# Masks first on ScalarE's queue, late weights held on SyncE's, and all steps in a new order: an attention and expert layer on eight cores

## The chip, the cores and the metric

The kernel runs on the eight cores of one Trainium2 chip (two dies of four cores). Every core computes two of sixteen sequences with the same program and its own data; nothing passes between cores. The time is the device time of the slowest core, in microseconds (us). A core has TensorE (PE; its weight loads are listed as PEld), VectorE (DVE), ScalarE (ACT), GpSimd (POOL) and SyncE (SP); each runs its own list of instructions in order and waits on semaphores. SyncE and ScalarE start the transfers between memory and the core, each on a queue of its own.

## The reference

For each of 16 sequences of 256 tokens with 256 features (`_xattn`: 16 query heads on 4 key heads of 16 features; `_ffn`: 8 experts, the best 2 taken):

```python
xn = layernorm(x)
Q, K, V = rope(xn @ w_q), rope(ctx @ w_k), ctx @ w_v
scores = where(kv_mask & query_mask, Q @ K.T / 4, lowest)
x = x + softmax(scores) @ V @ w_out
xn = layernorm(x)
x1 = xn + silu(pointwise(causal_conv3(xn)))
rw = softmax over the 2 best of (x1 @ router_w + router_b)
moe = sum_e rw[e] * silu(x1 @ expert_w[e] + expert_b[e]) @ out_w + out_b
h = rmsnorm(x1 + moe) * norm_w
x = x + h + gelu(h @ down_w + down_b) @ up_w + up_b
```

One mask says which keys count, the other which queries; a row without any is made uniform.

## The kernel before

A core's two sequences are four tiles of 128 tokens. **Order of work:** each piece of work is a small function (a step) of one engine, such as `masks`, `rope_q_part(i)` or `experts(n)`. The table `AT` gives each call of a step a beat. Every engine walks through the beats and emits its steps that are due, so the table decides nothing but the order of instructions on each engine. Waits are on semaphores, written inside the steps.

**Start.** SyncE's queue brings, in this order, `x` and `ctx_T` of the first sequence, the same of the second, then the late weights (`w_late`: w_out, pointwise, router, moe_out, down), the expert weights (2 MB), up weights, biases, conv columns and `norm_w`. ScalarE's queue brings the key and value weights, the query weights, the rope tables, and last the key mask (`key_m`, spread over all partitions) and the query mask (`tok_m`, 0.5 KB). GpSimd casts the key mask (`key_cast`) and permutes the key weights; VectorE makes the statistics of the layernorm (`ln1_stats`), the mask columns (`masks`, `key_column`), centres x (`centre`), and does rope. TensorE turns tiles by matmuls with the identity (`x_turn`, `k_turn`, `q_turn`), projects (`kv`, `q_proj`), and does warm-up matmuls on zeros (`FIRST_WARM`, `WARM`), which only serve its clock. ScalarE permutes `w_q` into `w_qp`, copies turned tiles out (`xT`, `kz`, `q_pair`) and splits weights: `w_hi` is the rounded part of an expert weight (`experts_first`, four pieces), and GpSimd makes the rest `w_lo` (`experts_rest`).

**Middle.** A `scores` matmul takes a pair of heads of a tile (32 in all); VectorE takes its row maxima (`maxima`). Negated and turned maxima go back into `q_pair` by a transfer from ScalarE's queue; `scores_T` then computes the shifted scores with the keys on the partitions, ScalarE the exp (`exp_chunk`, 32 of them, tile `probs`), and `values` the product with V.

**End.** Projection, second layernorm, convolution, gate, router; then 16 `experts` chunks of seven matmuls each, silu on ScalarE (tile `raw`), the weighted sum on VectorE (`mix`), output projection, norm, down, gelu, up and the store. ScalarE's exp and tanh need another table of functions than silu, and gelu a third; each change is an ACT_TABLE_LOAD.

Of the kernel before, what the change touches and what calls it, by code (L numbers as in the profile page):

```python
# [51 lines left out]
WARM = (3, 3, 5, 5, 17)  # L52
# [6 lines left out]
for _name, _size in W_SIZES:  # L59
# [21 lines left out]
    "bias_row": (36, 37),  # L81
    "store": (229, 231, 234, 238),
    "root1": (18, 33),
    "wk_permute": (13,),
    "q_rest": (27, 42, 72, 76),
    "key_cast": (11,),
    "qry_column": (13,),
    "fills": (14,),
    "bias_terms": (35,),
    "late_rest": (60,),  # L90
    "experts_rest": (37, 39, 44, 47, 50, 52, 55, 58),
    "root2": (96, 126, 147, 177),
    "route_gap": (128, 149, 182, 204),
    "routing": (131, 151, 183, 205),
    "root3": (200, 202, 221, 227),
    "residual": (208, 209, 224, 230),
    "ident_first": (7,),
    "wq_permute": (9, 10),
    "x_first": (17, 34, 42, 50),
    "k_first": (22, 57),  # L100
    "q_first": (26, 41, 70, 74),
    "k_pack0": (28, 29, 65, 73),
    "q_pack": (31, 33, 47, 48, 78, 79, 81, 84),
    "max_rows": (54, 82, 99, 115),
# [3 lines left out]
    "o_copy": (76, 108, 127, 159),
    "on_first": (90, 118, 139, 169),
    "z_taps": (112, 133, 161, 184),  # L110
    "gate_tanh": (120, 142, 171, 195),
    "u_first": (124, 145, 175, 196),
    "route_tanh": (130, 150, 183, 204),
    "expert_silu": (132, 139, 151, 154, 156, 164, 165, 176, 178, 186, 187, 190, 205, 208, 211, 215),
    "mix_first": (174, 194, 214, 221),
    "square": (199, 201, 220, 226),
    "h_first": (207, 218, 227, 232),
    "gelu": (222, 223, 231, 234),
    "late_first": (45,),
    "experts_first": (35, 37, 39, 43),  # L120
    "ln1_stats": (10, 15, 26, 32),
    "centre": (14, 31, 33, 45),
    "masks": (11,),
    "ln1_scales": (22, 67),
    "key_column": (16,),
    "rope_k_part": (18, 53),
    "k_rest": (25, 63),
    "k_pack1": (28, 29, 65, 74),
    "rope_q_part": (22, 38, 67, 71),
    "maxima": (  # L130
        35, 36, 41, 42, 44, 47, 49, 50, 57, 58, 60, 61, 64, 76, 77, 79, 81, 83, 84, 86, 89, 90, 92, 96, 98,
        100, 101, 102, 104, 105, 107, 110),
# [24 lines left out]
    "scores_T": (
        59, 60, 62, 63, 65, 65, 68, 71, 87, 88, 90, 93, 94, 99, 99, 102, 104, 105, 108, 109, 112, 113, 120,
        120, 123, 125, 127, 133, 133, 137, 143, 143),
    "values": (66, 73, 95, 106, 114, 125, 144, 157),  # L160
    "o_turn": (85, 110, 132, 163),
    "on_turn": (89, 116, 138, 168),
    "att_out": (91, 121, 141, 171),
    "x2_turn": (111, 131, 159, 181),
    "pointwise": (116, 138, 168, 193),
    "router": (124, 146, 177, 200),
    "experts": (128, 134, 147, 151, 154, 160, 164, 174, 178, 182, 185, 189, 202, 206, 209, 213),
    "mix_turn": (173, 192, 212, 220),
    "mix_out": (195, 198, 217, 223),
    "h_turn": (205, 216, 226, 230),  # L170
    "down": (221, 222, 229, 233),
    "up": (226, 228, 231, 235),
# [15 lines left out]
def build(nc, a, out):  # L188
# [11 lines left out]
    with ctx:  # L200
# [204 lines left out]
        def _(sp):  # L405
# [3 lines left out]
            sp.dma_start(ctx_T[:, 1], a["ctx_T"][1]).then_inc(S["ctx_in1"], 16)  # L409
            sp.dma_start(raw[:, EARLY:LATE], a["w_late"]).then_inc(S["w_late_in"], 16)  # L410
# [964 lines left out]
```

## Time and profile before

| what | us |
|---|---|
| median of 3 runs (145.56 to 147.5) | 146.62 |
| profiled execution, its own time | 147.9 |
| its span, slowest core (core 2) | 146.1 |
| spans of the eight cores | 140.3 to 146.1 |
| busy on core 2: PE, DVE, ACT, POOL | 111.4, 87.7, 70.6, 40.3 |

The span runs from the first to the last instruction of a core; the profiled execution's own time is 1.8 us longer. Times of rows are counted from the start of the span of core 2. A mean clock of 1 stands for 2.4 GHz of TensorE, 0.5 for 1.2 GHz.

### The profile page before, as it was taken

To read this page: it belongs to the slowest core of one execution; us is meant where nothing else is said; L and a number is where in the kernel's file an instruction comes from. 1 tells how busy PE (TensorE), PEld (TensorE's weight loads), DVE (VectorE), ACT (ScalarE), POOL (GpSimd) and SP (SyncE) were. 2 spreads that over 40 slices of the span, in tenths; PEclk is the share of its full clock that TensorE was granted. 3 is DMA by queue.
4 is the path that set the end of the run, shared out by engine and by line. 5 is a ranking of instruction groups with operands and counts; after the bars stand their busy time and mean duration, and the time that the engine had idled before them with its cause. 6 is when DMAs were issued, how large, how long until landed. Compare 5 with 4: busy or idle time off the path is not lost. (4 is left out here: it accounts for less than half of the span.)

```text
span 146.1 us, 1933 instructions; the slowest of 8 cores (140.3 to 146.1 us)
## 1 busy us (share of the span) xinstructions
PE 111.4 (76%) x615; PEld 82.9 (57%) x615; DVE 87.7 (60%) x203; ACT 70.6 (48%) x141; POOL 40.3 (28%) x84
## 2 busy tenths in 40 slices
PE   7400140859697499989999996499999999998992
PEld 4200130558366375566465785367678889987851
DVE  6600005678999976988976625272377768758241
ACT  0420000238680187747577798945364364344830
POOL 7500204213699501200200150033000250570440
PEclk9955555557999968999999999975899999999997
DMA  4999880000000000000000000000000000000022
GB/s 136 210 240 168 245 288 13 0 0 0 9 4 0 4 0 0 2 4 4 4 0 4 4 2 0 0 0 0 0 2 0 4 0 0 0 2 4 0 72 72
DMA packets 3258, 5.48 MB, mean 38 GB/s; under 512 B 1264, under 2 KB 2352, under 8 KB 3120
## 3 DMA queue, kind: packets, MB, share of 16 engines
q1 hardware_dynamic: 2240, 4.77, 12.0%
q10 hardware_dynamic: 1008, 0.59, 2.5%
q8 instruction: 5, 0.08, 0.2%
q14 instruction: 5, 0.04, 0.1%
HBM read 4.74 MB, written 0.52 MB: 36 GB/s over the span
## 5 line engine op out<-in xcount | busy, mean ns | idle before, releaser
L855 DVE TENSOR_REDUCE mx<-bank 128x2 f32<-128x512 f32 x32 | 21.2, 687 | 1.9 <-PE bank L1130 1.6
L645 ACT ACTIVATE probs<-bank 128x512 f32<-128x512 f32 x32 | 18.0, 595 | 6.4 <-PE bank L1151 5.6
L942 DVE SCALAR_TENSOR_TENSOR raw<-raw,rw 128x256 f32<-128x256 f32 x28 | 13.9, 497 | 9.5 <-ACT raw L683 8.4
L1130 PE MATMUL bank<-kz,q_pair 128*128 128x512 f32 x32 | 14.6, 476 | 4.3 <-DVE mx L855 4.2
L1024 PE MATMUL bank<-w_hi,q_tok 128*128 128x512 f32 (+1 forms) x40 | 16.9, 422 | 0.6 <-DVE q_tok L896 0.6
L1151 PE MATMUL bank<-q_pair,kz 128*128 128x256 f32 x64 | 13.8, 326 | 3.4 <-ACT probs L645 3.3
L683 ACT ACTIVATE raw<-bank 128x512 f32<-128x512 f32 x16 | 9.6, 598 | 13.9 <-PE bank L1030 9.8
L1025 PE MATMUL bank<-w_lo,q_tok 128*128 128x512 f32 (+1 forms) x40 | 15.8, 396 | 0.0
L1026 PE MATMUL bank<-w_hi,q_tok 128*128 128x512 f32 (+1 forms) x40 | 15.8, 395 | 0.0
L444 POOL TENSOR_SCALAR rstd<-mv 128x1 f32<-128x1 f32 (+1 forms) x6 | 1.6, 269 | 50.2 <-DVE mv L886 46.0
L1151 PEld LDWEIGHTS bank<-q_pair,kz 128*128 128x128 f32 x64 | 10.4, 203 | 7.8 <-ACT probs L645 7.2
L1030 PE MATMUL bank<-bias_rows,ones_b 128*128 128x512 f32 (+3 forms) x28 | 10.9, 389 | 0.0
L780 DVE TENSOR_REDUCE any_key<-key_m 128x2 f32<-128x512 uint8 x1 | 0.7, 686 | 16.4 <-DMA tok_m<-in_qmask_tok 16.4
L1130 PEld LDWEIGHTS bank<-kz,q_pair 128*128 128x128 f32 x32 | 6.1, 193 | 7.6 <-DVE mx L855 5.8
L573 ACT ACTIVATE xT<-bank 128x256 f32<-128x256 f32 x4 | 1.5, 377 | 18.1 <-PE bank L1035 18.1
L501 POOL TENSOR_TENSOR w_lo<-raw,w_hi 128x512 fp32r<-128x512 f32 x8 | 10.0, 1277 | 0.2 <-ACT w_hi L573 0.2
L1118 PE MATMUL bank<-unit,probs 128*128 128x1 bf16 x4 | 0.2, 165 | 12.3 <-POOL probs L475 12.3
L1024 PEld LDWEIGHTS bank<-w_hi,q_tok 128*128 128x128 f32 x40 | 8.1, 204 | 2.2 <-issue 1.1
L1111 PE MATMUL bank<-warm 128*128 128x256 bf16 x51 | 8.3, 325 | 1.1 <-POOL warm L448 1.1
L1164 PE MATMUL bank<-probs,v_aug 128*32 128x512 f32 x64 | 8.9, 630 | 0.2 <-ACT probs L645 0.2
L1026 PEld LDWEIGHTS bank<-w_hi,q_tok 128*128 128x128 f32 x40 | 8.1, 203 | 1.7
L1025 PEld LDWEIGHTS bank<-w_lo,q_tok 128*128 128x128 f32 x40 | 8.1, 203 | 1.1
(130 smaller groups left out, 231.7 us busy)
## 6 DMA issues: line engine op xcount, KB each, us to landing
raw<-in_w_experts SPq DMA_DIRECT2D x1, 2048.0 KB, 19.9
raw<-in_w_late SPq DMA_DIRECT2D x1, 840.0 KB, 13.4
x<-in_x_tok SPq DMA_DIRECT2D x2, 256.0 KB, 4.8
ctx_T<-in_ctx_T SPq DMA_DIRECT2D x2, 256.0 KB, 6.5
out_y<-probs SPq DMA_DIRECT2D x4, 128.0 KB, 1.7
raw<-in_w_q ACTq DMA_DIRECT2D x1, 256.0 KB, 6.0
w_kv<-in_w_kv ACTq DMA_DIRECT2D x1, 128.0 KB, 3.1
norm_w<-in_norm_w SPq DMA_DIRECT2D x1, 128.0 KB, 16.5
```

The costliest lines, as they stand in the source:

```text
L501: g.tensor_tensor(wx_part(w_lo, c, WX_RESTS), wx_part(raw, c, WX_RESTS), wx_part(w_hi, c, WX_RESTS).bitcast(F32), ALU.subtract).then_inc(S ...
L645: s_.activation(probs[:, kt, grp], ST_BANK[m % 2], ACT.Exp).then_inc(S["exp_ready"], 1)
L683: s_.activation(flat(ys[n % 4]), EX_BANK[n % 4], ACT.Silu).then_inc(S["ys_ready"], 1)
L855: v.tensor_reduce(mx[:, i].rearrange("p (a y) -> p a y", a=2)[:, :, c], S_BANK[n % 2].rearrange("p (a n) -> p a n", a=2), axis=AX.X, op=AL ...
L942: v.scalar_tensor_tensor(acc[i], ys[n % 4][:, k], weight, acc[i], ALU.mult, ALU.add).then_inc(S["comb_step"], 1)
L1024: t.matmul(dst, l_hi, r_hi, start=start, stop=False)
L1025: t.matmul(dst, l_hi, r_lo, start=False, stop=False)
L1026: return t.matmul(dst, l_lo, r_hi, start=False, stop=stop)
L1030: return t.matmul(dst, ones_b[0:rows, :], bias_rows[0:rows, at:at + n], start=False, stop=True)
L1130: t.matmul(S_BANK[n % 2], q_pair[:, s, c, q * P:(q + 1) * P], keys_of(s, c % NG), start=True, stop=True).then_inc(S["s_mm"], 1)
L1151: last = t.matmul(ST_BANK[m % 2][:, half * T:(half + 1) * T], kz[:, s, K_SLOTS[grp][half], kt * P:(kt + 1) * P], q_pair[:, s, grp::NG, q * ...
L1164: last = t.matmul(PV_BANK[32 * grp:32 * grp + 32], v_aug[:, s, kt, grp], probs[:, kt, grp], start=(kt == 0), stop=(kt == NT - 1))
```

## The change

Three edits. ScalarE's queue now brings the key mask and the query mask first, then key and value weights, the keys' rope table, the query weights and the queries' rope table. SyncE waits for the key mask, the query mask and the query weights before it issues the late weights, and with them all that stands behind them on its queue. And all beats of `AT` and the warm-ups are new; the list below shows two of the lines.

```diff
-WARM = (3, 3, 5, 5, 17)
+WARM = (3, 3, 23, 8, 2, 4, 1)
...
-    "masks": (11,),
-    "ln1_scales": (22, 67),
+    "masks": (21,),
+    "ln1_scales": (27, 32),
...
             sp.dma_start(ctx_T[:, 1], a["ctx_T"][1]).then_inc(S["ctx_in1"], 16)
+            sp.wait_ge(S["key_in"], 16)
+            sp.wait_ge(S["tok_in"], 16)
+            sp.wait_ge(S["w_q_in"], 16)
             sp.dma_start(raw[:, EARLY:LATE], a["w_late"]).then_inc(S["w_late_in"], 16)
             sp.dma_start(raw[:, EXPERTS_AT:], a["w_experts"]).then_inc(S["wx_in"], 16)
...
-            act.dma_start(w_kv[:, 0:2].rearrange("p a k n -> p (a k n)"), a["w_kv"]).then_inc(S["w_kv_in"], 16)
-            act.dma_start(raw[:, 0:EARLY], a["w_q"]).then_inc(S["w_q_in"], 16)
-            act.dma_start(rope_q, a["rope_q"]).then_inc(S["rope_q_in"], 16)
-            act.dma_start(rope_k, a["rope_k"]).then_inc(S["rope_k_in"], 16)
             act.dma_start(key_m8.rearrange("p b t -> p (b t)"),
                           a["key_mask"].rearrange("b t -> (b t)").partition_broadcast(P)).then_inc(S["key_in"], 16)
             act.dma_start(tok_m8, a["qmask_tok"]).then_inc(S["tok_in"], 16)
+            act.dma_start(w_kv[:, 0:2].rearrange("p a k n -> p (a k n)"), a["w_kv"]).then_inc(S["w_kv_in"], 16)
+            act.dma_start(rope_k, a["rope_k"]).then_inc(S["rope_k_in"], 16)
+            act.dma_start(raw[:, 0:EARLY], a["w_q"]).then_inc(S["w_q_in"], 16)
+            act.dma_start(rope_q, a["rope_q"]).then_inc(S["rope_q_in"], 16)
```

Lines of the changed kernel stand three further down. ScalarE's list between the copy of the first keys (`k_tok`) and the second query tile, before and after; `xT1` is the second tile of x turned, `w_hi` a piece of the split experts, `q_pair` the packed queries that the scores read:

```order
L573 ACTIVATE k_tok<-kf0 128x20x16
L573 ACTIVATE q_tok<-qf0 128x64x8
L573 ACTIVATE kz<-bank2 64x4x128
L573 ACTIVATE kz<-bank3 64x4x128
L573 ACTIVATE q_pair<-bank0 128x4x128
L573 ACTIVATE q_pair<-bank1 128x4x128
L573 ACTIVATE xT1<-bank5 128x256
L573 ACTIVATE w_hi<-raw 128x1024 x3
L573 ACTIVATE q_tok<-qf1 128x64x8
```

After the change:

```order
L576 ACTIVATE k_tok<-kf0 128x20x16
L576 ACTIVATE kz<-bank2 64x4x128
L576 ACTIVATE kz<-bank3 64x4x128
L576 ACTIVATE xT1<-bank5 128x256
L576 ACTIVATE q_tok<-qf0 128x64x8
L576 ACTIVATE w_hi<-raw 128x1024
L576 ACTIVATE q_pair<-bank0 128x4x128
L576 ACTIVATE q_pair<-bank1 128x4x128
L576 ACTIVATE q_tok<-qf1 128x64x8
```

The first piece of `w_hi`, which waits for the expert weights, moved from behind the two packs of `q_pair` to ahead of them.

TensorE's list from the first projection to the first scores (`bank<-kz,q_pair`), before; `warm` are warm-ups, `k_tok`, `xc1` and `q_tok` the turns of keys, of the second tile of x and of queries:

```order
L1067 MATMUL bank6<-w_qp,xT0 128x256 x2
L1082 MATMUL bank2<-ident,k_tok 128x128 x4
L1082 MATMUL bank3<-ident,k_tok 128x128 x4
L1105 MATMUL bank0<-ident,q_tok 128x128 x4
L1105 MATMUL bank1<-ident,q_tok 128x128 x4
L1035 MATMUL bank5<-ident,xc1 128x128 x2
L1130 MATMUL bank0<-kz,q_pair 128x512
```

After the change:

```order
L1070 MATMUL bank6<-w_qp,xT0 128x256 x2
L1114 MATMUL bank4<-warm 128x256 x23
L1085 MATMUL bank2<-ident,k_tok 128x128 x4
L1085 MATMUL bank3<-ident,k_tok 128x128 x4
L1038 MATMUL bank5<-ident,xc1 128x128 x2
L1114 MATMUL bank4<-warm 128x256 x8
L1070 MATMUL bank5<-w_qp,xT1 128x256 x2
L1108 MATMUL bank0<-ident,q_tok 128x128 x4
L1108 MATMUL bank1<-ident,q_tok 128x128 x4
L1114 MATMUL bank4<-warm 128x256 x2
L1133 MATMUL bank0<-kz,q_pair 128x512
```

Three groups of warm-ups and the second query projection now stand ahead of the first scores.

ScalarE's list where the last exps (`probs`) and the first silus (`raw`) take turns, before:

```order
L677 ACTIVATE top_th<-top_d 128x1
L683 ACT_TABLE_LOAD
L683 ACTIVATE raw<-bank 128x512
L660 ACTIVATE z<-bank 128x2x128
L663 ACTIVATE mid<-bank,columns 128x128 x2
L645 ACT_TABLE_LOAD
L645 ACTIVATE probs<-bank 128x512 x2
L573 ACTIVATE mid<-bank 128x256
L683 ACT_TABLE_LOAD
L683 ACTIVATE raw<-bank 128x512
L645 ACT_TABLE_LOAD
L645 ACTIVATE probs<-bank 128x512
```

After the change:

```order
L680 ACTIVATE top_th<-top_d 128x1
L686 ACT_TABLE_LOAD
L686 ACTIVATE raw<-bank 128x512
L576 ACTIVATE mid<-bank 128x256
L648 ACT_TABLE_LOAD
L648 ACTIVATE probs<-bank 128x512 x2
L686 ACT_TABLE_LOAD
L686 ACTIVATE raw<-bank 128x512
```

Before, two more exps and a further load for silu follow behind the rows shown; after, the last silu shown has no exp behind it any more.

## Rows read from the trace of the kernel before

**Rows 1.** Spans of cores, us, and mean granted clock of TensorE:

```profile
core 1: 140.3 us, clock 0.911
core 2: 146.1 us, clock 0.865
```

**Rows 2.** Table of waits: us in total, times, longest:

```profile
DVE any_key L780 <- DMA tok_m<-in_qmask_tok: 16.4, 1, 16.4
```

**Rows 3.** Timeline, issues of transfers on ScalarE's and SyncE's queue: start, duration:

```profile
2.14 0.46 ACTq L578 DMA_DIRECT2D rope_k<-in_rope_k  x1
2.62 0.45 ACTq L579 DMA_DIRECT2D key_m<-in_key_mask  x1
3.10 0.45 ACTq L581 DMA_DIRECT2D tok_m<-in_qmask_tok  x1
...
2.57 0.43 SPq L410 DMA_DIRECT2D raw<-in_w_late  x1
3.04 0.43 SPq L411 DMA_DIRECT2D raw<-in_w_experts  x1
```

**Rows 4.** Table of issues: KB each, us from issue to landing:

```profile
raw<-in_w_experts SPq DMA_DIRECT2D x1, 2048.0 KB, 19.9
raw<-in_w_late SPq DMA_DIRECT2D x1, 840.0 KB, 13.4
...
key_m<-in_key_mask ACTq DMA_DIRECT2D x1, 64.0 KB, 14.0
...
rope_k<-in_rope_k ACTq DMA_DIRECT2D x1, 32.0 KB, 7.9
...
tok_m<-in_qmask_tok ACTq DMA_DIRECT2D x1, 0.5 KB, 20.1
```

**Rows 5.** Stretches: length, busy per engine, clock, DMA share, GB/s:

```profile
24.00:34.60 10.60, 6.98 (x27) 5.61 (x28) 7.78 (x26) 3.26 (x6) 2.54 (x4) 0.50 0.00 0
```

**Rows 6.** Timeline of TensorE at the start: start, length, what, idle before:

```profile
26.97 2.04 PE L1067 MATMUL bank<-w_qp,xT 128*128 128x256 f32 x4
...
30.89 1.97 PE L1082 MATMUL bank<-ident,k_tok 128*128 128x128 f32 x8 [1.88 <-DVE k_tok L825]
...
34.64 1.11 PE L1130 MATMUL bank<-kz,q_pair 128*128 128x512 f32 x2
...
46.24 2.02 PE L1111 MATMUL bank<-warm 128*128 128x256 bf16 x17
```

**Rows 7.** Stretches of the middle, columns as in rows 5 (PE, PEld, DVE, ACT, POOL):

```profile
34.60:77.00 42.40, 36.42 (x210) 24.50 (x208) 37.06 (x68) 25.68 (x48) 15.60 (x18) 0.95 0.01 3
...
97.50:103.50 6.00, 6.00 (x15) 4.72 (x16) 1.92 (x7) 2.08 (x3) 2.39 (x9) 0.52 0.00 0
```

**Rows 8.** Timeline of ScalarE, start:

```profile
7.24 1.15 ACT L592 ACTIVATE w_qp<-raw 128x256 f32<-128x256 f32 x2 [2.05 <-DMA raw<-in_w_q]
...
33.75 0.60 ACT L573 ACTIVATE q_pair<-bank 128x512 fp32r<-128x512 f32 x1 [0.20 <-PE bank L1105]
...
35.09 0.38 ACT L573 ACTIVATE xT<-bank 128x256 f32<-128x256 f32 x1
35.36 2.01 ACT L573 ACTIVATE w_hi<-raw 128x1024 fp32r<-128x1024 f32 x2
```

**Rows 9.** Stretches of the start, the last two columns DMA share and GB/s:

```profile
0.00:2.00 2.00, 0.91 (x5) 0.67 (x6) 0.81 (x2) 0.00 (x0) 1.10 (x8) 1.00 0.23 15
12.00:14.00 2.00, 0.00 (x0) 0.00 (x0) 0.00 (x0) 0.00 (x0) 0.00 (x0) 0.50 1.10 202
18.00:20.00 2.00, 1.84 (x8) 1.55 (x8) 0.00 (x0) 0.00 (x0) 0.00 (x0) 0.50 0.99 320
```

**Rows 10.** Timeline of ScalarE, one of the table loads:

```profile
91.19 1.28 ACT L683 ACT_TABLE_LOAD   x1
```

**Rows 11.** Timeline of TensorE, scores_T behind ScalarE's exps:

```profile
90.04 0.50 PE L1151 MATMUL bank<-q_pair,kz 128*128 128x256 f32 x2 [1.24 <-ACT probs L645]
...
95.05 0.51 PE L1151 MATMUL bank<-q_pair,kz 128*128 128x256 f32 x2 [2.07 <-ACT probs L645]
```

More of the change, by code:

```diff
@@ L80 @@
 AT = {
-    "bias_row": (36, 37),
-    "store": (229, 231, 234, 238),
-    "root1": (18, 33),
+    "bias_row": (35, 36),
+    "store": (236, 239, 243, 245),
+    "root1": (14, 20),
     "wk_permute": (13,),
-    "q_rest": (27, 42, 72, 76),
+    "q_rest": (33, 41, 60, 70),
     "key_cast": (11,),
-    "qry_column": (13,),
-    "fills": (14,),
+    "qry_column": (15,),
+    "fills": (16,),
     "bias_terms": (35,),
-    "late_rest": (60,),
-    "experts_rest": (37, 39, 44, 47, 50, 52, 55, 58),
-    "root2": (96, 126, 147, 177),
@@ L108 @@
[L108 to L119, printed above, removed]
@@ new lines @@
+    "ident_first": (7,),
+    "wq_permute": (12, 12),
+    "x_first": (17, 30, 40, 41),
+    "k_first": (21, 47),
+    "q_first": (31, 39, 57, 68),
+    "k_pack0": (27, 29, 53, 59),
+    "q_pack": (36, 37, 48, 49, 65, 70, 80, 84),
+    "max_rows": (67, 85, 102, 122),
+    "exp_chunk": (
+        74, 75, 77, 78, 81, 86, 88, 89, 90, 95, 96, 97, 99, 103, 106, 107, 108, 111, 114, 115, 120, 121,
+        127, 128, 129, 133, 135, 138, 141, 142, 149, 153),
+    "o_copy": (93, 112, 136, 158),
+    "on_first": (105, 119, 148, 179),
@@ new lines @@
+    "z_taps": (116, 131, 168, 192),
+    "gate_tanh": (126, 140, 178, 203),
+    "u_first": (137, 143, 179, 203),
+    "route_tanh": (144, 159, 195, 212),
+    "expert_silu": (144, 154, 160, 164, 165, 171, 172, 182, 183, 188, 195, 199, 212, 214, 219, 221),
+    "mix_first": (197, 198, 225, 229),
+    "square": (207, 208, 231, 234),
+    "h_first": (217, 218, 237, 239),
+    "gelu": (226, 230, 240, 241),
+    "late_first": (46,),
+    "experts_first": (34, 42, 44, 51),
+    "ln1_stats": (10, 11, 13, 16),
@@ new lines @@
+    "centre": (15, 26, 27, 31),
+    "masks": (21,),
+    "ln1_scales": (27, 32),
+    "key_column": (24,),
+    "rope_k_part": (17, 44),
+    "k_rest": (23, 49),
+    "k_pack1": (32, 34, 57, 59),
+    "rope_q_part": (28, 35, 54, 65),
+    "maxima": (
+        39, 40, 41, 47, 50, 51, 53, 60, 68, 70, 71, 73, 76, 77, 79, 80, 86, 87, 89, 90, 92, 95, 96, 98, 102,
+        103, 105, 106, 110, 112, 114, 117),
+    "negate": (62, 82, 99, 119),
+    "normalise": (100, 116, 143, 175),
+    "add_stats": (108, 123, 153, 186),
@@ new lines @@
+    "apply_norm": (113, 129, 157, 190),
+    "conv": (120, 133, 170, 194),
+    "silu_residual": (127, 141, 179, 204),
+    "u_rest": (138, 144, 182, 208),
+    "top_two": (131, 146, 192, 211),
+    "mix": (148, 158, 160, 164, 168, 173, 177, 183, 199, 201, 206, 209, 215, 217, 221, 224),
+    "mix_rest": (198, 198, 227, 230),
+    "scale_h": (212, 213, 234, 237),
+    "result": (235, 238, 239, 243),
+    "scale_norm_w": (43,),
+    "keep_warm": (11, 17, 20, 29, 36, 55, 67),
+    "key_turn": (13,),
@@ L157 @@
+    "max_turn": (66, 83, 101, 120),
     "scores_T": (
[L158 to L172, printed above, removed]
+        72, 73, 76, 77, 79, 84, 84, 88, 89, 93, 94, 96, 97, 103, 104, 105, 109, 109, 113, 113, 116, 116,
+        125, 126, 128, 131, 131, 135, 139, 140, 146, 146),
+    "values": (80, 91, 98, 110, 118, 132, 152, 154),
+    "o_turn": (95, 113, 139, 170),
+    "on_turn": (102, 117, 144, 177),
+    "att_out": (106, 120, 150, 181),
@@ L173 @@
+    "x2_turn": (115, 130, 166, 191),
+    "pointwise": (122, 136, 175, 200),
+    "router": (129, 145, 190, 208),
+    "experts": (141, 147, 156, 160, 163, 167, 171, 178, 183, 187, 192, 197, 209, 212, 217, 220),
+    "mix_turn": (195, 196, 223, 226),
+    "mix_out": (202, 205, 228, 231),
+    "h_turn": (215, 216, 236, 238),
+    "down": (224, 225, 238, 239),
+    "up": (233, 235, 241, 242),
 }
```

59 lines of the change are left out of this document (14 added, 45 removed).

## The prediction

> **What bounds the kernel now.** I read the spans of the cores first [rows 1]: the slowest core needs 146.1 us, the quickest 140.3, with the same program. Then the busy shares by slice, which are thin until about a quarter of the span: this is where the wait has to be looked for. The table of waits gives it at once: VectorE stands for 16.4 us before its first mask instruction, until the query mask has landed [rows 2]. In the order of VectorE that step stands second behind the fills, so centring, rope and everything that TensorE could do with them stand behind it.
>
> Why half a kilobyte takes so long is read from two views together. The issue rows show when each transfer was started [rows 3], the table of issues how long it took to land [rows 4]. Added up: the last small table that came in unhindered, rope_k, at 2.14 + 7.9 = 10.0 us; the late weights at 2.57 + 13.4 = 16.0 and the key mask at 2.62 + 14.0 = 16.6; the expert weights at 3.04 + 19.9 = 22.9 and the query mask at 3.10 + 20.1 = 23.2. Each mask stands fifth and sixth on ScalarE's queue and lands just after the fifth and sixth transfer of SyncE's queue. So the two queues share the engines turn by turn, and a small transfer is as late as the large one beside it. From 23.3 us on the program runs, on a clock granted at half (1.2 GHz) [rows 5], and the first scores start at 34.64 [rows 6]. After that VectorE is busy 37.1 of 42.4 us until the maxima end at 77.0 [rows 7], and then TensorE's expert matmuls and ScalarE share the limit. Landing the masks early can therefore move the whole rest forward, if nothing else is late in their place.
>
> **The start, after the change.** *Early transfers.* The six of ScalarE's queue and the first four of SyncE's are the same bytes as before, and nothing large stands beside them. The last of them was in at 10.0 us while it already shared with the late weights [rows 3, 4]. The masks, now first and second, land well before; the query weights are fifth. I put their landing at 9.5 us. They served at 7.24 before [rows 8]: moving them back costs 2.3 us on ScalarE, hidden before under the mask wait, now on the path.
>
> *The wait that is added.* SyncE now stands until the query weights are in. Behind its wait are six issues: late weights, expert weights, up weights, biases, columns, norm weights. Their readers are ScalarE (the split of the experts into w_hi, and of moe_out), GpSimd (bias terms and the rests), VectorE (scaling of norm_w, now directly behind the first three maxima) and TensorE (attention output, much later). The one that comes soonest is the split of the experts: in the new order ScalarE makes the first piece of w_hi ahead of both packs of q_pair, and scores need those packs. Before, it came behind them.
>
> When do the experts land? SyncE issues at 9.5, the experts 0.5 later, but the queue is served in order from about 1 us after the issue (the first 2 us of the program moved 15 GB/s [rows 9]): 10.6. To move are 840 + 2048 KB, 2.96 MB. At the 202 GB/s of the stretch 12 to 14 us, where only the late weights and the key mask moved, that is 14.6 us, landing at 25.2; at the 320 GB/s of the stretch 18 to 20 us, experts alone, 9.2 us, landing at 19.8 [rows 9]. I take each at its own row: 0.86 / 202 + 2.10 / 320 = 4.3 + 6.6, landing at 21.5. So the experts are not later than the 22.9 of before: the time of the hold is won back since nothing small interrupts them. One piece of w_hi is 1.0 us (two in 2.01) [rows 8]: ScalarE reaches the packs at 22.5, between 20.8 and 26.2.
>
> The Trainium skill (DMA: Bandwidth & Descriptors, "Rules for kernel authors") says the opposite of this hold: issue a DMA early and wait for it late, so that its fixed cost lies under other work. By that rule the hold would cost what it lasts, which is the second rival; in the trace of before the early issue is what kept the masks until 23.2.
>
> *TensorE's side.* The new order puts 23 warm-up matmuls between the first query projection and the turn of the keys, and eight more before the second projection; before, none stood there. From the landing of the query weights: permuting them 1.15, copy of xT 0.38 [rows 8], projection 2.04, warm-up, key turn 1.97, turn of x 0.7, eight warm-ups, second projection, first query turn 1.0 [rows 6]. A warm-up costs 2.02 / 17 = 0.12 us at 2.4 GHz [rows 6], twice that at 1.2 GHz, which is what the stretch 24 to 34.6 was granted [rows 5]. All at the low level: 9.5 + 1.2 + 0.4 + 2.0 + 5.5 + 2.0 + 0.7 + 1.9 + 2.0 + 1.0 = 26.2; with the level up once the 23 begin: 9.5 + 1.2 + 0.4 + 2.0 + 2.8 + 1.0 + 0.4 + 1.0 + 1.1 + 0.5 = 19.9. The middle is 23.0. I take VectorE's part of it (statistics, masks, the ropes of the keys and of two query tiles) to lie beside this chain; the rope of the second query tile could stick out at the end of it by one step, which the upper bound holds.
>
> The later of the two sides, about 23.1, plus one pack of 0.60 [rows 8] and the hand-over, gives first scores at **24.0 us**, against 34.64: **10.6 us** earlier. With the bounds of both sides it is 20.6 + 0.7 to 26.2 + 0.7, so 21.3 to 27.
>
> **The middle.** From the first scores to the last maximum VectorE has nearly the same instructions. One rope of a query tile and one centring come ahead of it, one normalising comes into it. The rests of the expert weights on GpSimd fall into it as before. I take 0, and for the bounds 1.5 us either way.
>
> **The tables.** ScalarE loads a table of functions seven times before and five times after. Both switches that go lie where the last chunks of exp and the first expert silus take turns: a load is 1.28 us [rows 10]. TensorE stood there for the exps 1.24 and 2.07 us [rows 11], and ScalarE's row is the one that is full in that stretch, so I put both on the path: 2 x 1.28 = **2.6 us**. The lower bound is 0, if the one silu that is left between exps holds them as long. Directly behind this place stands a stretch of 6.0 us with the clock at 0.52 and only 15 matmuls, about half the work of that time, so some 2.9 us [rows 7]. It came after TensorE's two idles. The quick core 1 of rows 1 shows how far one program comes apart by such stretches. It may go with the shorter idles or come back at another place; I leave it in, and give the 2.9 us to the lower end. The ends of the program, with the last two tiles' norm, turn, down and up, are ordered anew by tile pairs, the same latencies in another order: 0.
>
> **Sum.** 10.6 + 2.6 = 13.2 us. The profiled execution took 147.9 us with a span of 146.1, and the median of the runs is 146.62, 1.3 below. Taken from the median: 146.6 - 13.2 = **133.4 us**.
>
> **Rivals.** *The new order brings its own clock stretch.* TensorE does little but warm-ups until 24 us, and then still depends on VectorE's maxima and ScalarE's exps. If one more stretch like the 6.0 us at 0.52 [rows 7] falls into expert matmuls, 2.9 us go: 136.3. For it: six of the eight cores needed 143.1 us or more, against the 140.3 of the quickest [rows 1]. Against: shorter waits for exps.
>
> *The hold costs its whole length.* The late weights start 9.5 - 2.6 = 6.9 us later; if they land that much later as well, the experts are in at 29.8 and first scores come at 29.8 + 1.0 + 0.7 = 31.5, only 3.1 us early. With the tables: 146.6 - 5.7 = 140.9. It is what the rule of the Trainium skill named above (DMA: Bandwidth & Descriptors, "Rules for kernel authors") comes to here. For it: their bytes are the same, and start later. Against: of the 22.9 us, about 10 went to the early bytes, which still go first, and between 10 and 16 us the engines moved at two thirds of what they did later [rows 9].
>
> *Slower than before: the small transfers are slow by themselves.* If the 6.6 us from rope_k to the key mask and the 6.6 from there to the query mask [rows 3, 4] are their own price, then put first they hold ScalarE's queue for 13 us, and the query weights come at the old end of that queue, 23.2. SyncE is held until then, and at 202 GB/s the experts land at 23.2 + 1.1 + 14.6 = 38.9, first scores at 40.6, 6.0 later than before; less 2.6: 150.0. The change is slower from an experts' landing at about 35.5 on. Against: both masks landed within 0.7 us after a large transfer of the other queue, and at 320 GB/s the engines were full with experts while the half kilobyte waited [rows 9]. A milder form of it ends at no change, 146.
>
> **How the numbers follow.** Forecast 0.70 (133.4), clock stretch 0.14 (136.3), hold 0.09 (140.9), small transfers slow 0.04 slower and 0.03 without a change. The range has to leave out no more than 2 in 10: below, the early bound of the first scores or the vanished clock stretch, 133.4 - 2.9 - 2.5 = 128.0; above, 140.0, which covers the late bound of the start (27 instead of 24: 136.4) with a clock stretch on top, and leaves out the hold and the slow transfers. Within 2% (2.9 us, about what a measurement of this kernel can tell from no change) lies only the milder form: same 0.03, slower 0.04, faster 0.93.
>
> **What would show it.** In the table of waits VectorE's 16.4 us before the masks is gone; both masks land before 7 us, the query weights near 9.5, the experts between 20 and 25; ScalarE's first w_hi starts at the landing of the experts and is the last thing that the first packs wait for; the first scores start near 24; maxima end near 66; two table loads among the last exps and first silus instead of four ahead of the last exp. Wrong it would be if the query weights land far behind 10 us, if the maxima take more than 45 us, or if exps end later behind the last maximum than they did before.

## The result and the profile after

The changed kernel takes 130.25 us (median of 4 runs, 130.1 to 131.37); the kernel before beside it took 147.05 (145.56 to 147.5). The ratio is 0.889, with a 95% interval of 0.881 to 0.897: 16.8 us less. The forecast was 133.4, in a range of 128 to 140. Ratios and their intervals, here and below, leave out executions in which one die ran slower at a lower clock; medians do not.

The spans of the cores, first and slowest shown. They were 140.3 to 146.1 before [rows 1] and are 122.1 to 128.4 now:

```profile
core 0: 122.1 us, clock 0.986
...
core 3: 128.4 us, clock 0.929
```

The table of waits on core 3 (us in total, times, longest). VectorE's 16.4 us for the query mask [rows 2] are gone; two other transfers are waited for now, and TensorE waits 1.1 us in all for exps, where it waited 3.3:

```profile
SPq L412 <- DMA raw<-in_w_q: 8.1, 1, 8.1
...
ACT w_hi L576 <- DMA raw<-in_w_experts: 5.6, 1, 5.6
...
PE bank L1133 <- ACT q_pair L576: 5.0, 1, 5.0
...
PE bank L1154 <- ACT probs L648: 1.1, 3, 0.5
```

The table of issues (KB each, us from issue to landing), against [rows 4]:

```profile
raw<-in_w_experts SPq DMA_DIRECT2D x1, 2048.0 KB, 14.2
raw<-in_w_late SPq DMA_DIRECT2D x1, 840.0 KB, 6.5
...
raw<-in_w_q ACTq DMA_DIRECT2D x1, 256.0 KB, 8.0
...
key_m<-in_key_mask ACTq DMA_DIRECT2D x1, 64.0 KB, 4.7
...
tok_m<-in_qmask_tok ACTq DMA_DIRECT2D x1, 0.5 KB, 7.0
```

With the starts of the issues in the timeline below (0.74, 1.17, 2.61 and 11.03), the key mask is in at 5.4, the query mask at 8.2, the query weights at 10.6 and the experts at 25.2 us. The experts are the ones to look at. The timeline of core 3 (start, length, what, idle before and its releaser), engine by engine, answers to [rows 3, 6, 8, 11]:

```profile
0.74 0.40 ACTq L578 DMA_DIRECT2D key_m<-in_key_mask  x1
1.17 0.45 ACTq L580 DMA_DIRECT2D tok_m<-in_qmask_tok  x1
...
2.61 0.99 ACTq L583 DMA_DIRECT2D raw<-in_w_q  x1
...
11.03 0.43 SPq L414 DMA_DIRECT2D raw<-in_w_experts  x1
...
14.64 2.69 PE L1114 MATMUL bank<-warm 128*128 128x256 bf16 x23
...
20.68 1.09 PE L1108 MATMUL bank<-ident,q_tok 128*128 128x128 f32 x8 [0.28 <-POOL q_tok L469]
...
26.96 0.77 PE L1133 MATMUL bank<-kz,q_pair 128*128 128x512 f32 x1 [4.98 <-ACT q_pair L576]
...
25.28 1.06 ACT L576 ACTIVATE w_hi<-raw 128x1024 fp32r<-128x1024 f32 x1 [5.55 <-DMA raw<-in_w_experts]
26.24 1.07 ACT L576 ACTIVATE q_pair<-bank 128x512 fp32r<-128x512 f32 x2
...
77.95 1.28 ACT L686 ACT_TABLE_LOAD   x1
...
80.14 1.28 ACT L648 ACT_TABLE_LOAD   x1
...
82.54 1.28 ACT L686 ACT_TABLE_LOAD   x1
```

The turned queries lay ready at 21.8; the packs stood in ScalarE's order behind `w_hi`, which stood until the experts landed. So the first scores start at 26.96, 7.7 us earlier than the 34.64 of before. The cores differ mainly in this: their experts land between 19.9 (core 0) and 25.2, their first scores start between 21.6 (core 0) and 27.0, and from there every core needs 100.4 to 102.5 us.

The stretches (length, busy time of PE, PEld, DVE, ACT, POOL, granted clock, DMA share, GB/s), against [rows 7, 9]:

```profile
10.00:12.00 2.00, 2.00 (x10) 1.97 (x11) 0.67 (x4) 1.16 (x2) 1.84 (x5) 0.50 0.02 4
12.00:14.00 2.00, 2.00 (x8) 1.35 (x6) 1.90 (x10) 0.85 (x2) 1.29 (x3) 0.50 0.38 128
...
18.00:20.00 2.00, 2.00 (x15) 1.62 (x14) 1.19 (x2) 1.73 (x4) 0.10 (x1) 1.00 0.95 254
...
26.96:67.12 40.16, 35.44 (x190) 24.50 (x194) 32.94 (x63) 24.85 (x49) 13.86 (x14) 0.90 0.01 2
76.60:90.00 13.40, 13.40 (x74) 9.76 (x73) 7.15 (x20) 10.16 (x18) 4.37 (x14) 1.00 0.00 1
```

The 17.7 us between the two profiled spans (146.1 and 128.4) fall into three parts: 7.7 ahead of the first scores; 2.2 from there to the last negated maximum (42.4 us before, 40.2 now); 7.8 behind it (69.1 before, 61.3 now). In the last part TensorE is busy 13.40 of 13.40 us where the experts begin, and the stretch at a clock of 0.52 [rows 7] has no successor.

### The profile page after: what moved, and what is told of

It is laid out like the page before. It is cut to its first block, busy times and chain, and to the rows that moved or that the text cites. A ratio compares the mean times of both kernels' runs of the same rounds, so it can differ in the third digit from the quotient of the medians.

```text
span 128.4 us, 1955 instructions; the slowest of 8 cores (122.1 to 128.4 us)
## 1 busy us (share of the span) xinstructions
PE 108.7 (85%) x626; PEld 82.3 (64%) x626; DVE 84.1 (66%) x203; ACT 67.0 (52%) x139; POOL 40.6 (32%) x84
## 4 chain that ended last, share of the span: by engine, by line
PE 60%; DMA 17%; DVE 9%; ACT 5%; issue 4%; ACTq 2%; POOL 1%; SPq 0%; DVEq 0%
DMA raw<-in_w_experts 11%; PE bank L1027 7%; PE bank L1028 7%; PE bank L1029 7%; PE bank L1154 6%; PE bank L1133 6%; DMA raw<-in_w_q 6%; PE bank L1167 5%; PE bank L1033 4%; PE bank L1038 3%; PE bank L1204 3%; PE bank L1188 3%; DVE mx L858 2%; DVE kf L817 2%; PE bank L1177 1%
## 5 line engine op out<-in xcount | busy, mean ns | idle before, releaser
L1133 PE MATMUL bank<-kz,q_pair 128*128 128x512 f32 x32 | 15.7, 511 | 8.9 <-ACT q_pair L576 5.0
L1027 PE MATMUL bank<-w_hi,q_tok 128*128 128x512 f32 (+1 forms) x40 | 16.0, 399 | 0.0
L1028 PE MATMUL bank<-w_lo,q_tok 128*128 128x512 f32 (+1 forms) x40 | 14.9, 372 | 0.0
L1029 PE MATMUL bank<-w_hi,q_tok 128*128 128x512 f32 (+1 forms) x40 | 14.9, 372 | 0.0
L1154 PE MATMUL bank<-q_pair,kz 128*128 128x256 f32 x64 | 12.5, 302 | 1.1 <-ACT probs L648 1.1
L1154 PEld LDWEIGHTS bank<-q_pair,kz 128*128 128x128 f32 x64 | 9.7, 189 | 4.1 <-ACT probs L648 2.8
L1114 PE MATMUL bank<-warm 128*128 128x256 bf16 x62 | 10.4, 326 | 1.1 <-POOL warm L451 1.1
L1114 PEld LDWEIGHTS bank<-warm 128*128 128x128 bf16 x62 | 7.1, 117 | 3.4 <-POOL warm L451 1.1
L1027 PEld LDWEIGHTS bank<-w_hi,q_tok 128*128 128x128 f32 x40 | 7.5, 188 | 2.0 <-issue 1.0
L1029 PEld LDWEIGHTS bank<-w_hi,q_tok 128*128 128x128 f32 x40 | 7.5, 188 | 1.5
L576 ACT ACTIVATE w_hi<-raw 128x1024 fp32r<-128x1024 f32 (+1 forms) x5 | 4.6, 966 | 5.6 <-DMA raw<-in_w_experts 5.6
L1049 PE MATMUL bank<-w_kv,ctx_T 128*128 128x128 f32 x16 | 4.0, 429 | 3.2 <-POOL w_kv L462 3.2
```

The source lines that it names most:

```text
L1027: t.matmul(dst, l_hi, r_hi, start=start, stop=False)
L1028: t.matmul(dst, l_hi, r_lo, start=False, stop=False)
L1029: return t.matmul(dst, l_lo, r_hi, start=False, stop=stop)
L1114: t.matmul(WARM_AT, warm[:, 0:P], warm, start=True, stop=True)
L1133: t.matmul(S_BANK[n % 2], q_pair[:, s, c, q * P:(q + 1) * P], keys_of(s, c % NG), start=True, stop=True).then_inc(S["s_mm"], 1)
L1154: last = t.matmul(ST_BANK[m % 2][:, half * T:(half + 1) * T], kz[:, s, K_SLOTS[grp][half], kt * P:(kt + 1) * P], q_pair[:, s, grp::NG, q * ...
```

## The experiments

My theory after the result: the queues (masks first, SyncE's wait) free the start, and independently of them the new order frees the last stage, by taking away TensorE's waits for exps and the clock stretch behind them. The rival: the queues bring nearly all, and the order only moves waits about. Every run is timed beside the kernel before on the same chip (medians there 146.36 to 146.77), except that the changed kernel has its own ratio above.

**e1, the queues alone.** The kernel before with the issues of ScalarE's queue and SyncE's wait as in the change:

```diff
+            sp.wait_ge(S["key_in"], 16)
+            sp.wait_ge(S["tok_in"], 16)
+            sp.wait_ge(S["w_q_in"], 16)
-            act.dma_start(w_kv[:, 0:2].rearrange("p a k n -> p (a k n)"), a["w_kv"]).then_inc(S["w_kv_in"], 16)
-            act.dma_start(raw[:, 0:EARLY], a["w_q"]).then_inc(S["w_q_in"], 16)
-            act.dma_start(rope_q, a["rope_q"]).then_inc(S["rope_q_in"], 16)
-            act.dma_start(rope_k, a["rope_k"]).then_inc(S["rope_k_in"], 16)
+            act.dma_start(w_kv[:, 0:2].rearrange("p a k n -> p (a k n)"), a["w_kv"]).then_inc(S["w_kv_in"], 16)
+            act.dma_start(rope_k, a["rope_k"]).then_inc(S["rope_k_in"], 16)
+            act.dma_start(raw[:, 0:EARLY], a["w_q"]).then_inc(S["w_q_in"], 16)
+            act.dma_start(rope_q, a["rope_q"]).then_inc(S["rope_q_in"], 16)
```

> Both queue edits (masks first, SyncE's hold), but the order of steps and the warm-ups of before. Theory A, the new order brings more than half of the 16.8 us: the stretch from the first scores to the end stays as before, 107 to 111.5 us, first scores come at 20 to 24, ScalarE loses some 3 to 4 us at its first w_hi, which waits for the experts: 133 to 137 us. Theory B, the queues bring nearly all and the order only its two table loads: 130 to 133 us, the stretch behind the first scores shrinks too.

Measured: 134.61 us (134.24 to 135.41), 0.918 of the 146.66 beside it. On core 0 of this run the first scores start at 19.56, but TensorE's wait for the exps and the slow clock behind it are back:

```profile
19.56 1.29 PE L1133 MATMUL bank<-kz,q_pair 128*128 128x512 f32 x2
...
81.35 0.51 PE L1154 MATMUL bank<-q_pair,kz 128*128 128x256 f32 x2 [2.08 <-ACT probs L648]
```

The stretch behind that wait, on the same core:

```profile
83.00:89.00 6.00, 6.00 (x20) 4.61 (x17) 1.98 (x8) 2.51 (x4) 2.73 (x9) 0.51 0.00 0
```

In the old order the packs stand ahead of `w_hi`, so the experts hold up no scores. From first scores to the end it needs 112.8 us, like the 111.5 of before.

**e2, the order alone.** The old queues with all beats of `AT` and the warm-ups of the change (two lines of them):

```diff
-WARM = (3, 3, 5, 5, 17)
+WARM = (3, 3, 23, 8, 2, 4, 1)
...
-    "expert_silu": (132, 139, 151, 154, 156, 164, 165, 176, 178, 186, 187, 190, 205, 208, 211, 215),
+    "expert_silu": (144, 154, 160, 164, 165, 171, 172, 182, 183, 188, 195, 199, 212, 214, 219, 221),
```

> The new order of steps and warm-ups, but the queues of before (masks last on ScalarE's queue, no hold). Theory A: the masks land at 23 again, first scores at 32 to 34, but the stretch behind them is the 100.4 to 102.4 us of the changed kernel: 135 to 138 us. Theory B: the stretch is two table loads shorter than before, 105 to 109 us: 140 to 144 us.

Measured: 135.65 us (135.15 to 137.07), ratio 0.922 (0.916 to 0.929). On its slowest core, 5, with a span of 135.3, the first scores start hardly earlier than the 34.64 of before [rows 6]:

```profile
33.97 0.47 PE L1130 MATMUL bank<-kz,q_pair 128*128 128x512 f32 x1
```

From there to the end it is 101.3 us. So the order takes about 10 us out of what lies behind the first scores, whenever they start. The rival is out. The two halves, 12.0 and 11.0, add up to 6.2 us more than the whole change brings: that much is lost when both are made.

**e3, no hold.** The changed kernel without SyncE's three waits:

```diff
-            sp.wait_ge(S["key_in"], 16)
-            sp.wait_ge(S["tok_in"], 16)
-            sp.wait_ge(S["w_q_in"], 16)
```

> The changed kernel without SyncE's three waits. If the hold only costs (idle engines for 2 to 3 us, experts at 25.3 instead of some 22.9): 127 to 129 us. If it protects what stands fifth and sixth on ScalarE's queue: the query weights land near 16, the queries' rope table beside the experts near 22 to 23, and the first scores come at 27 to 28, not earlier than with the hold: 130 to 132 us.

Measured: 131.73 us (131.43 to 133.87), ratio 0.897 (0.890 to 0.903). The interval overlaps that of the changed kernel (0.881 to 0.897): the hold does not show in the time. That the masks come first does. In the trace the hold does show. On core 3 the query weights are in at 15.7 instead of 10.6, the experts at 21.8 instead of 25.2, and ScalarE waits 8.3 us for the first (3.0 with the hold) and no longer for the second:

```profile
15.73 1.15 ACT L592 ACTIVATE w_qp<-raw 128x256 f32<-128x256 f32 x2 [8.28 <-DMA raw<-in_w_q]
...
27.09 0.47 PE L1130 MATMUL bank<-kz,q_pair 128*128 128x512 f32 x1
```

The first scores start at 27.09, with the hold at 26.96: one wait has taken the place of the other, as the second case of the expectation has it.

**e4, packs first.** In the changed kernel the first packs of `q_pair` move ahead of the first piece of `w_hi`, with GpSimd's rests behind:

```diff
-    "experts_rest": (36, 39, 44, 46, 49, 52, 55, 57),
+    "experts_rest": (42, 43, 44, 46, 49, 52, 55, 57),
-    "experts_first": (34, 42, 44, 51),
+    "experts_first": (42, 42, 44, 51),
```

> The changed kernel with the first piece of w_hi (and GpSimd's first two rests) moved behind the two packs of q_pair, the second query tile and the copies of xT, so that the first scores no longer wait for the expert weights. If the landing of the experts is what holds the start: first scores at 22 to 23 instead of 27, and 126 to 128.5 us, as the maxima have work until the experts land. If something behind it is as late (second rope of keys beside GpSimd's rests): no change, 129.5 to 130.5 us.

Measured: 126.61 us (126.31 to 126.87), ratio 0.864 (0.856 to 0.871), clear of the changed kernel's. The timeline of its slowest core, span 124.6: the scores no longer wait, and `w_hi` waits beside them:

```profile
22.46 0.47 PE L1133 MATMUL bank<-kz,q_pair 128*128 128x512 f32 x1
...
25.99 3.47 ACT L576 ACTIVATE w_hi<-raw 128x1024 fp32r<-128x1024 f32 x4 [1.96 <-DMA raw<-in_w_experts]
```

This is where 3.6 of the 6.2 us that e1 and e2 had in excess went: into one step of ScalarE that stands ahead of the packs. Where the other 2.6 went isn't shown.

**e5, two more table loads.** In the changed kernel the second silu goes back ahead of the last exps:

```diff
-    "expert_silu": (144, 154, 160,
+    "expert_silu": (144, 152, 160,
```

> One number of the order is changed: the second expert silu goes back ahead of the last exps, so that ScalarE loads its tables seven times again, as in the kernel before. Theory A (the table loads stand on the path, through TensorE's wait for the exps): 2 x 1.28 = 2.6 us come back, so about 132.8 against 130.25; TensorE shows a wait for an exp of 1 us or more ahead of an expert matmul again, and if the stretch at half clock follows that wait, another 2.9, 135.7. Theory B (TensorE is behind with its own work there, busy 13.40 of 13.40 us in the changed kernel, and covers two more loads): 130.2, within 0.5, and no wait of TensorE of 1 us for an exp.

Measured: 133.65 us (133.33 to 139.49), ratio 0.913 (0.909 to 0.918). The spans fall into two groups; of the first, core 3, of the second, core 4:

```profile
core 3: 126.1 us, clock 0.959
core 4: 131.8 us, clock 0.935
```

On core 4, TensorE's wait for an exp, and the clock behind it:

```profile
85.06 1.94 PE L1167 MATMUL bank<-probs,v_aug 128*32 128x512 f32 x8 [2.64 <-ACT probs L648]
```

```profile
84.00:88.00 4.00, 2.94 (x11) 1.09 (x12) 1.10 (x3) 1.92 (x5) 0.16 (x2) 0.60 0.00 0
```

Core 3 has the same wait, 2.62 us, but keeps its clock behind it:

```profile
80.00:84.00 4.00, 3.25 (x18) 2.00 (x19) 0.81 (x2) 2.77 (x6) 1.12 (x4) 1.00 0.00 0
```

Core 3 needs 104.0 us from its first scores (22.14) to the end, core 4 105.7 (from 26.06); in the changed kernel it is 100.4 to 102.5. Two loads are 2.56 us, the wait is 2.64, and on core 4 the clock adds to it. Theory A holds, with the clock on four of the eight cores.

**e6, two fewer.** The first silu waits until the last exps are done:

```diff
-    "expert_silu": (144, 154, 160,
+    "expert_silu": (153, 154, 160,
```

> The first expert silu waits until the last exp is done, so that ScalarE loads its tables three times instead of five. Theory A (each load on the path): 2.6 us less, about 127.7. Theory B (TensorE is the bound of that stretch, busy 13.40 of 13.40 us, and the loads lie beside it): 130.2, within 0.5; if the silu that now comes late makes mixing on VectorE and the next bank of TensorE wait, up to 1.5 us more, 131.7.

Measured: 130.45 us (130.29 to 130.95), ratio 0.891 (0.888 to 0.895): no change. Two loads more cost 3.4 us above, two fewer save nothing here. The two that go lie beside a TensorE that is busy anyway, 13.40 of 13.40 us from 76.6 on.

**e7, query weights on SyncE's queue, no hold.** They go ahead of the late weights:

```diff
-            sp.wait_ge(S["key_in"], 16)
-            sp.wait_ge(S["tok_in"], 16)
-            sp.wait_ge(S["w_q_in"], 16)
+            sp.dma_start(raw[:, 0:EARLY], a["w_q"]).then_inc(S["w_q_in"], 16)
...
-            act.dma_start(raw[:, 0:EARLY], a["w_q"]).then_inc(S["w_q_in"], 16)
```

> No wait of SyncE; the query weights move from ScalarE's queue to the fifth place of SyncE's queue, directly ahead of the late weights. Theory A (the landing of the experts sets the start, and the hold left the engines idle for 2 us or more): query weights in near 10 us, the experts near 22 to 23 instead of 25.3, first scores 2 to 3 us earlier, about 127.8. Theory B (the experts come no earlier, since the rest of ScalarE's queue now shares the engines with late weights and experts): 130.2, within 1.

Measured: 127.91 us (127.51 to 129.76), ratio 0.871 (0.869 to 0.874): 2.3 less than the changed kernel, the time of theory A. Its reason came in part. On cores 0 to 3 the experts land at 19.7 to 21.9 (19.9 to 25.2 in the changed kernel), and ScalarE waits for them 1.6 us at most (5.6); but the query weights are in at 10.8 to 13.5, not near 10. Dropping the hold alone (e3) gained nothing, since there they came at 13.3 to 16.4; without a hold, their place ahead of the large weights in the same queue is what gains.

**e8, the same with the packs first.** The edits of e7 and e4.

> As the run with the query weights on SyncE's queue, and in ScalarE's order the first packs of the query pairs stand ahead of the first pieces of the experts, so that scores don't wait for the expert weights at all. Theory A (with the experts out of the way the turn of the queries, 21.8 us in the changed kernel, is the limit, and it hangs on the query weights): 126.6 as with the packs first alone, or down to 125.5 if the query weights land a microsecond earlier. Theory B (the experts, now used later but landing earlier, still hold ScalarE behind the packs, and with it the first exps): 128 or more, no better than the run with the packs first alone.

Measured: 127.48 us (127.12 to 129.12), ratio 0.869 (0.866 to 0.873). The two edits don't add: with the packs first the query weights are what is left, and on SyncE's queue without the hold they come at 12.95 on the slowest core, against 11.86 in e4, while late weights and experts, issued at 4.08 and 6.14, are on their way beside them:

```profile
12.95 1.16 ACT L592 ACTIVATE w_qp<-raw 128x256 f32<-128x256 f32 x2 [6.91 <-DMA raw<-in_w_q]
```

There the first scores start at 25.18, against 22.46 in e4. Of these 2.7 us 1.1 are the query weights; most of the rest is the clock, granted at half from 10 to 18 us, at which the 23 warm-ups take 4.05 us instead of 2.67:

```profile
16.36 4.05 PE L1111 MATMUL bank<-warm 128*128 128x256 bf16 x23
```

The reason that theory B gave, ScalarE held behind the packs, isn't in the trace; neither theory had this one.

**e9, the old order with five table loads.** The kernel before with one step and its reader moved:

```diff
-    "expert_silu": (132, 139, 151,
+    "expert_silu": (132, 147, 151,
-    "mix": (138, 140, 150,
+    "mix": (138, 147, 150,
```

> The kernel before with one step moved: the second expert silu and the mixing that reads it stand behind the last exp, so that ScalarE loads its tables five times instead of seven; queues and the rest of the order are the old ones. Theory A (in the old order the two loads stand on the path through TensorE's wait of 2.07 us for the last exps, as the prediction had it): 2.1 to 2.6 us less, about 144.2; with the stretch at half clock behind that wait gone as well, 141.2. Theory B (what the new order brings in the last stage comes from other work of TensorE that lies ahead of the expert matmuls, not from the loads): 146.5, within 0.7.

Measured: 140.95 us (140.29 to 142.05) beside 146.36, ratio 0.964 (0.959 to 0.968): 5.4 us from moving one silu. On core 2, the stretch that answers to the second of [rows 7] has 34 matmuls in its 6 us instead of 15:

```profile
97.10:103.10 6.00, 6.00 (x34) 4.04 (x33) 4.65 (x14) 3.95 (x9) 2.05 (x7) 1.00 0.00 1
```

Of TensorE's two waits for exps [rows 11] one is left:

```profile
89.63 0.50 PE L1151 MATMUL bank<-q_pair,kz 128*128 128x256 f32 x2 [1.24 <-ACT probs L645]
```

What of the 5.4 us is the wait, and what the clock? Core 1 of the kernel before, the quick one of [rows 1], tells: it has the same waits, and its clock stays up behind them:

```profile
92.15 0.50 PE L1151 MATMUL bank<-q_pair,kz 128*128 128x256 f32 x2 [2.07 <-ACT probs L645]
...
96.00:100.00 4.00, 4.00 (x24) 2.63 (x22) 1.97 (x5) 2.83 (x4) 1.30 (x5) 1.00 0.00 0
```

From the end of the first wait, that of 1.24 us, to the end of the span the slowest core of before needs 56.1 us, its core 1 53.2, and every core of e9 50.6 to 50.7. So the two loads cost 2.5 us through the wait, and the clock stretch behind it 2.9. The stretch follows the wait of 2.07 us on seven of the eight cores of before and on seven in e1 (on one of them shorter), and the wait of 2.6 us on four in e5; on the others it doesn't come. In e9, where only the wait of 1.24 us is left, no core has it. So the wait brings the stretch often and not always, but the time is that of the slowest core.

**e10, packs first without warm-ups.** e4 without the 23 and the 8 ahead of the first scores:

```diff
-WARM = (3, 3, 23, 8, 2, 4, 1)
+WARM = (3, 3, 0, 0, 2, 4, 1)
```

> The run with the packs first, less the 23 and the 8 warm-up matmuls that stand between the first query projection and the second. Theory A (they stand on TensorE's chain to the first scores, 2.67 and 1.04 us, and the clock stays up without them): first scores up to 3.7 us earlier, about 123. Theory B (without them the clock is granted at half for the turns and the projection behind, which then take twice their 1.04 + 0.38 + 1.13 + 1.09 us, and the first scores and turns of the keys too): what is left out comes back, 126 to 128.

Measured: 125.79 us (125.31 to 126.35), ratio 0.858 (0.853 to 0.864), which overlaps that of e4. On its slowest core, 2, first scores start at 19.71, against 22.46 on that of e4. The clock of core 2 is 1.00 from 12 us on without the warm-ups, and it drops at 28, where TensorE has little to do:

```profile
12.00:16.00 4.00, 3.50 (x17) 2.33 (x15) 3.69 (x17) 1.45 (x4) 0.99 (x3) 1.00 1.02 269
...
28.00:32.00 4.00, 2.70 (x7) 1.61 (x7) 3.47 (x6) 2.98 (x5) 4.00 (x4) 0.50 0.00 0
```

The same stretch on e4's slowest core, 7, whose clock drops later (0.60 from 32 to 36):

```profile
28.00:32.00 4.00, 1.72 (x11) 1.17 (x10) 3.87 (x5) 3.13 (x6) 4.00 (x4) 0.97 0.03 3
```

The warm-ups stood on the chain to the first scores, as theory A says, but most of what their loss wins is given back behind. It is the quickest of all by its median; whether it beats e4 stays open.

**e11, packs first with query weights second on ScalarE's queue.**

```diff
-            act.dma_start(key_m8.rearrange("p b t -> p (b t)"),
-                          a["key_mask"].rearrange("b t -> (b t)").partition_broadcast(P)).then_inc(S["key_in"], 16)
-            act.dma_start(tok_m8, a["qmask_tok"]).then_inc(S["tok_in"], 16)
             act.dma_start(w_kv[:, 0:2].rearrange("p a k n -> p (a k n)"), a["w_kv"]).then_inc(S["w_kv_in"], 16)
-            act.dma_start(rope_k, a["rope_k"]).then_inc(S["rope_k_in"], 16)
             act.dma_start(raw[:, 0:EARLY], a["w_q"]).then_inc(S["w_q_in"], 16)
+            act.dma_start(rope_k, a["rope_k"]).then_inc(S["rope_k_in"], 16)
+            act.dma_start(key_m8.rearrange("p b t -> p (b t)"),
+                          a["key_mask"].rearrange("b t -> (b t)").partition_broadcast(P)).then_inc(S["key_in"], 16)
+            act.dma_start(tok_m8, a["qmask_tok"]).then_inc(S["tok_in"], 16)
             act.dma_start(rope_q, a["rope_q"]).then_inc(S["rope_q_in"], 16)
```

> The run with the packs first, with ScalarE's queue in another order: key and value weights, query weights, rope of the keys, then the two masks and the rope of the queries. The hold is the same. Theory A (with the packs first the start hangs on the landing of the query weights, 10.6 to 11.9 us): they land near 8.5, first scores up to 1.5 us earlier, the experts too, about 125.3. Theory B (the projection of keys and values and the turn of x are due no earlier): 126.6, within 0.5.

Measured: 126.57 us (124.97 to 127.76), ratio 0.858 (0.850 to 0.866), which overlaps that of e4: the time leaves open whether anything is gained. The trace bears out theory B. On core 2 the query weights are in at 7.0, 3.5 us earlier than on the same core of e4, but the first scores start at 22.40 against 22.33. GpSimd casts the key mask ahead of the key weights, and now waits for that mask:

```profile
9.28 0.61 POOL L478 CAST probs<-key_m 128x512 bf16<-128x512 uint8 x1 [3.66 <-DMA key_m<-in_key_mask]
```

The projection of keys and values behind it starts at 10.39, in e4 at 9.60, and the turn of x and the query projection stand behind that in TensorE's order.

**e12, queues and five loads in the old order.** The edits of e1 and e9 together.

> The two smallest pieces together: the kernel before with the new order of the queues and SyncE's wait, and the second expert silu with its mixing behind the last exp; the rest of the old order stays. Theory A (the queues and the two loads with the clock stretch behind them are independent and are what the change lives on): 134.6 - 5.4 = 129.2, about as quick as the whole change. Theory B (one of the two hides the other, or the rest of the new order carries a part of its own): the gains don't add, 131 or more.

Measured: 130.31 us (129.79 to 137.45) beside 146.77, ratio 0.885 (0.880 to 0.890). That is 1.1 above the 129.2 of theory A and below the 131 of theory B. In ratios the two gains, 0.082 and 0.036, add up to 0.882, inside the interval: that they are independent, theory A, fits within what the runs can tell. Two small edits give the time of the whole change. e4 is 3.7 us below it; so the rest of the new order is worth something like that by this difference, and the piece of `w_hi` ahead of the packs takes it away again.

## Why the prediction was right, and which of its steps were not

The forecast was 3.2 us too long. Behind that stand larger errors of opposite sign, in spans: the start was taken 2.9 us too good, the middle 2.2 and the tables 5.2 too poor. That they partly cancel is luck.

*The bound, and the masks' lateness:* right. With the masks first they land at 5.4 and 8.2 us instead of 16.6 and 23.2, and VectorE's wait is gone. The query mask, foreseen before 7, is 1.2 us later, and nobody waits for it. The Trainium skill (DMA: Bandwidth & Descriptors, "Queues, rings and completion order") says that each engine takes turns between the queues it has work for. The masks of before, landing just behind the large transfers [rows 3, 4], agree, and so does the half kilobyte in at 8.2 us now, with nothing above 256 KB beside it.

*The start:* 10.6 us foreseen, 7.7 found. TensorE's side, put midway between two levels of the clock, came 1.2 early: 23.0 foreseen, turned queries ready at 21.8. That ScalarE's first `w_hi` would wait for the experts and hold the first packs was foreseen, too. The step that failed is the sum for the experts' landing, "landing at 21.5" and "the time of the hold is won back": on the slowest core they land at 25.2. Of the 3.7 us between, 1.1 are the query weights, in at 10.6 instead of the 9.5 assumed. Another 1.2 are the start of the queue: the late weights are in at 17.2 (10.66 + 6.5), by the sum at 14.9, and 10 to 12 us moved 4 GB/s, 12 to 14 us 128. The last 1.4 are the experts, alone from there on: 8.0 us instead of 6.6, with 254 GB/s between 18 and 20, where I had put 320. The sum also gave one landing for eight cores. Core 0 has its experts at 19.9, earlier than by the sum, but the time follows the latest; why the cores differ isn't shown. e4 shows what it cost. A slip without weight: of the lower bounds, the later side is 20.8 and not 20.6, so 21.5 for the first scores; the range is worked out with 21.5.

*The middle:* 0 foreseen, 2.2 found. "Nearly the same instructions" on VectorE was wrong: it was busy 37.1 us there before and 32.9 now. Part of the reason is in the last section.

*The tables:* 2.6 foreseen; 7.8 us went behind the last maximum. That the two loads were on the path through TensorE's waits was right (e9, e5). The choice that failed stands behind it: "I leave it in, and give the 2.9 us to the lower end". The slow stretch came behind the wait that I took away, and e9 shows both going at once, 2.5 and 2.9 us for one moved silu. Core 1, which the prediction names, had the same wait without the stretch. The other 2.4 us of the 7.8 I can put down only in part: the first wait for exps, 1.24, has shrunk to 0.5 in its longest; the rest wasn't tried apart.

*The rivals.* A clock stretch of its own did not come in the last stage; it came in the middle, which was granted 0.90 instead of 0.95 and was shorter all the same. The hold did not cost its length, and by e3 it costs or brings nothing that the runs can tell: what the query weights gain by it, the experts lose. The rule of the Trainium skill that the prediction weighed (DMA: Bandwidth & Descriptors, "Rules for kernel authors") would have had the hold cost up to its 8.1 us. No run shows that: e3 drops the hold and gains nothing, e7 gains 2.3 us only together with another place for the query weights, and e8, without the hold, does no better than e4 with it. The small transfers were not slow by themselves.

## What to carry to other kernels

Before a large step is put into an engine's order ahead of a small one, ask for what data it waits: one piece of `w_hi` ahead of two packs cost 3.6 us. When a wait of TensorE is followed by a stretch at half clock, look at the other cores: where the same wait often has that stretch behind it, taking the wait away takes both, 5.4 us here instead of 2.5. And a load, a transfer or a warm-up is priced by whether TensorE has other work there: two table loads cost 3.4 us in one place and nothing in another.

## What the runs showed of the chip that I had not expected

VectorE's instructions from SBUF to SBUF became up to seven times longer while GpSimd made the rests `w_lo`. From the trace of the kernel before, its timeline, VectorE and then GpSimd:

```profile
37.81 1.54 DVE L847 TENSOR_TENSOR qf<-rq 128x256 f32<-128x256 f32 x1
...
44.79 1.19 DVE L865 SCALAR_TENSOR_TENSOR neg_max<-mx,neg_max 128x16 fp32r<-128x16 f32 x1
...
55.93 0.43 DVE L847 TENSOR_TENSOR qf<-rq 128x256 f32<-128x256 f32 x1
...
61.97 0.17 DVE L865 SCALAR_TENSOR_TENSOR neg_max<-mx,neg_max 128x16 fp32r<-128x16 f32 x1
...
36.56 2.51 POOL L501 TENSOR_TENSOR w_lo<-raw,w_hi 128x512 fp32r<-128x512 f32 x2 [0.16 <-ACT w_hi L573]
...
40.94 7.46 POOL L501 TENSOR_TENSOR w_lo<-raw,w_hi 128x512 fp32r<-128x512 f32 x6
```

The same addition takes 1.54 us beside `w_lo` and 0.43 without; the negation 1.19 and 0.17. The surplus, 1.11 and 1.02, is less than one `w_lo` of 1.25. The Trainium skill (SBUF — State Buffer, "SBUF: two separate sides") says that VectorE and GpSimd share a pair of ports which one of them holds for a whole instruction; the rows agree. In the changed kernel both groups run at their short length (one of these additions, at 39.17, lies beside a `w_lo`; there it is the `w_lo` that is longer, 1.49 us):

```profile
L850 DVE TENSOR_TENSOR qf<-rq 128x256 f32<-128x256 f32 x2 | 0.8, 424 | 0.1
...
L868 DVE SCALAR_TENSOR_TENSOR neg_max<-mx,neg_max 128x16 fp32r<-128x16 f32 x3 | 0.5, 176 | 0.1
```

But the rope of the second keys (`kf`) still meets `w_lo`:

```profile
31.84 2.42 DVE L817 TENSOR_TENSOR kf<-rk 128x64 f32<-128x64 f32 x2
```

These two additions take 0.35 us for the first keys, at 12.53, where no `w_lo` runs. The copy behind them takes 1.14 us instead of 0.18. Before, they and one centring (1.20 us instead of 0.36) were stretched as well. Over all of these, by the short lengths, the surplus in the middle is 5.6 us before and 3.0 in the changed kernel: the new order takes away about half of it. That the middle's 2.2 us are these was not tried by itself; VectorE also has one rope of a query tile and two centrings less there.
